# The modulation's weights in two transfers, fewer products of ones, and a new order and new engines for many steps

## What was changed

The modulation's weights come in two transfers: two of six parts (shift and scale of the attention) on ScalarE's queue, the other four on SyncE's, behind x. The product of the first two parts is issued first; that of the others after the second chunk's transposition. The products of ones go from 9 ahead of everything and 12 between the first products to 6 ahead and 5 in the bank of the first key product, before it. Keys of the later three chunks of the first layer are no longer masked in four passes out of the bank by ScalarE, but taken once and masked by GpSimd. ScalarE and VectorE get some of the maskings, shifts, residuals, subtractions and end additions that GpSimd had, VectorE some of ScalarE's takings; ORDER and BANKS are new throughout, with the same products. Branches for steps that this setting doesn't use (EVICTED is empty) are cut here.

```diff
-K_MASKED = {0, 1, 2, 3, 4}
+K_MASKED = {0, 1}
 SGROUPS = [(0,), (1,), (2, 3), (4, 5), (6, 7), (8, 9), (10, 11), (12, 13), (14, 15), (16, 17), (18, 19), (20, 21), (22, 23)]
 TURN_TILED = False
 ZERO_K = (0, 0)
 ZERO_V = (0, 0)
-WARM = 9
-ON = {'adjf': 'act',
+WARM = 6
+FILL = {('k', 0): 5}
+EVICTED = set()
+ON = {'addx': 'pool',
+ 'adjf': 'act',
  'brep': 'act',
  'consts': 'pool',
  'dense': 'pe',
+ 'evict': 'act',
  'exp': 'act',
  'fetch': 'sp',
  'fill': 'pe',
...
  'ya': 'pool',
  'yb': 'pool',
  'zero': 'pool',
- ('shift', (0, 0)): 'dve',
- ('spread', ('k1', 0, 0)): 'pool',
- ('spread', ('k1', 0, 1)): 'pool',
+ ('resid1', 1): 'dve',
+ ('resid2', 2): 'dve',
+ ('shift', (0, 0)): 'pool',
+ ('shift', (0, 1)): 'dve',
+ ('shift', (0, 3)): 'dve',
+ ('shift', (1, 1)): 'dve',
+ ('shift', (1, 2)): 'dve',
+ ('spread', ('k', 2)): 'pool',
+ ('spread', ('k', 3)): 'pool',
+ ('spread', ('k', 4)): 'pool',
+ ('spread', ('k1', 0, 0)): 'dve',
+ ('spread', ('k1', 0, 1)): 'act',
  ('spread', ('k1', 1, 0)): 'pool',
  ('spread', ('k1', 1, 1)): 'pool',
- ('spread', ('k1', 2, 0)): 'pool',
- ('spread', ('k1', 2, 1)): 'pool',
- ('spread', ('k1', 3, 0)): 'pool',
+ ('spread', ('k1', 2, 0)): 'act',
+ ('spread', ('k1', 2, 1)): 'act',
+ ('spread', ('k1', 3, 0)): 'act',
  ('spread', ('k1', 3, 1)): 'pool',
- ('spread', ('v', 0)): 'dve',
- ('spread', ('v', 1)): 'pool',
+ ('spread', ('v', 0)): 'pool',
+ ('spread', ('v', 1)): 'act',
  ('spread', ('v', 2)): 'pool',
- ('spread', ('v', 3)): 'pool',
- ('spread', ('v', 4)): 'pool',
+ ('spread', ('v', 3)): 'act',
+ ('spread', ('v', 4)): 'act',
  ('spread', ('v1', 3, 1)): 'act',
  ('sub', 5): 'pool',
- ('sub', 6): 'pool',
- ('sub', 7): 'pool',
+ ('sub', 6): 'dve',
+ ('sub', 7): 'dve',
  ('sub', 8): 'pool',
  ('sub', 9): 'pool',
  ('sub', 10): 'pool',
  ('sub', 11): 'pool',
- ('sub', 12): 'pool'}
+ ('sub', 12): 'pool',
+ ('ya', 2): 'dve',
+ ('ya', 5): 'dve',
+ ('ya', 7): 'dve',
+ ('yb', 5): 'dve',
+ ('zero', 'vz1a'): 'act'}
...
- 'yT': 'act'}
-BANKS = {('cmod', 1): 0,
- ('cmod', 0): 1,
- ('xnT', 0): 0,
- ('xnT', 1): 0,
- ('v', 0): 1,
- ('k', 0): 2,
- ('q', 0): 3,
- 'qz': 0,
- ('k', 1): 0,
- ('q', 1): 2,
+ 'yT': 'act',
+ (('k', 3), 0): 'dve',
+ (('k1', 0, 0), 0): 'dve',
+ (('k1', 0, 1), 0): 'dve',
+ (('k1', 1, 0), 0): 'dve',
+ (('k1', 1, 1), 0): 'dve',
+ (('q', 1), 0): 'dve',
+ (('q', 3), 0): 'dve',
+ (('q1', 0, 0), 0): 'dve',
+ (('q1', 2, 0), 0): 'dve',
+ (('sbtok', 0), 0): 'dve',
+ (('x2tok', 0), 0): 'dve',
+ (('x2tok', 2), 0): 'dve',
+ (('yT', 3), 0): 'dve'}
...
-ORDER = [('zero', 'v1_ones'), ('ident', 0), ('zero', 'pad'), ('zero', 'v0_ones'), ('masks', 0), ('consts', 0),
- ('zero', 'vz1b'), ('gbias', 0), ('plus1', 0), ('stats', (0, 0)), ('silu', 0), ('dense', ('cmod', 1)),
- ('rstd', (0, 0)), ('dense', ('cmod', 0)), ('sel', 0), ('take', (('cmod', 1), 0)), ('fill', (0, 1)), ('apply', 0),
- ('stats', (0, 1)), ('dense', ('xnT', 0)), ('fill', (1, 8)), ('take', (('cmod', 0), 0)), ('rstd', (0, 1)),
- ('stats', (0, 2)), ('zero', 'vz1a'), ('fetch', 0), ('take', (('xnT', 0), 0)), ('apply', 1), ('fetch', 2),
- ('shift', (0, 0)), ('dense', ('xnT', 1)), ('stats', (0, 3)), ('fetch', 1), ('dense', ('v', 0)),
...
+ORDER = [('zero', 'vz1a'), ('zero', 'pad'), ('consts', 0), ('ident', 0), ('zero', 'v0_ones'), ('zero', 'vz1b'),
+ ('masks', 0), ('gbias', 0), ('plus1', 0), ('stats', (0, 0)), ('rstd', (0, 0)), ('silu', 0), ('dense', ('cmod', 0)),
+ ('sel', 0), ('apply', 0), ('take', (('cmod', 0), 0)), ('dense', ('xnT', 0)), ('stats', (0, 1)),
+ ('take', (('xnT', 0), 0)), ('zero', 'v1_ones'), ('stats', (0, 2)), ('rstd', (0, 1)), ('shift', (0, 0)),
+ ('fetch', 1), ('apply', 1), ('rstd', (0, 2)), ('dense', ('k', 0)), ('stats', (0, 3)), ('fetch', 2),
+ ('dense', ('v', 0)), ('take', (('k', 0), 0)), ('dense', ('xnT', 1)), ('dense', ('cmod', 1)), ('fetch', 0),
+ ('take', (('k', 0), 3)), ('take', (('xnT', 1), 0)), ('take', (('k', 0), 1)), ('rstd', (0, 3)), ('apply', 2),
+ ('take', (('k', 0), 2)), ('dense', ('q', 0)), ('shift', (0, 1)), ('take', (('q', 0), 0)), ('dense', ('xnT', 2)),
+ ('take', (('cmod', 1), 0)), ('apply', 3), ('dense', ('k', 1)), ('dense', ('q', 1)), ('take', (('xnT', 2), 0)),
...
+ ('store', (4, 6)), ('values', 23), ('mult', 11), ('recip', 12), ('ya', 6), ('mult', 12), ('yb', 6), ('ya', 7),
+ ('relu', 6), ('yb', 7), ('store', (6, 7)), ('relu', 7), ('store', (7, 8))]
...
             if stage == "spread":
-                return spread_done[key], 1 if engine_of(stage, key) in ("pool", "dve") else 16 * spread_rows(key)
+                return spread_done[key], 16 * spread_rows(key) if by_transfer(key) else 1
             engine = engine_of(stage, key)
             same = [k for s, k in ORDER if s == stage and engine_of(s, k) == engine]
             return ready[engine, stage], same.index(key) + 1
+
+        def by_transfer(key):
+            return key[0] == "v1" or engine_of("spread", key) == "sp"
 
...
+            if name == "act":
+                for i in range(HI):
+                    ins = engine.activation(to[:, i, :], of, ACT.Copy, scale=mask[:, i:i + 1])
+                return ins
             return engine.tensor_tensor(to, of.unsqueeze(1).broadcast_to([P, HI, n]),
                                         mask.unsqueeze(2).broadcast_to([P, HI, n]), ALU.mult)
...
+            sp.dma_start(w_ada_sb[:, 2 * P:6 * P], w_ada[:, 2 * P:6 * P]).then_inc(ld["ada1"], 16)
             sp.dma_start(w_rest_sb[:, :, :], w_rest.rearrange("p (j o) -> p j o", o=P)).then_inc(ld["rest"], 16)
...
                 for s in fresh("pe", *bank_freed(name)):
                     pe.wait_ge(*s)
+                for i in range(FILL.get(name, 0)):
+                    pe.matmul(ps[:, 0:P], ones[:, :], ones[:, :], start=True, stop=True)
                 if kind == "cmod":
-                    for s in fresh("pe", ("load", "ada"), ("silu", 0)):
+                    for s in fresh("pe", ("load", f"ada{name[1]}"), ("silu", 0)):
                         pe.wait_ge(*s)
                     for j in range(*ADA_PARTS[name[1]]):
                         ins = pe.matmul(ps[:, j * B:(j + 1) * B], w_ada_sb[:, j * P:(j + 1) * P], silu_c[:, :],
...
-            act.dma_start(w_ada_sb[:, :], w_ada).then_inc(ld["ada"], 16)
+            act.dma_start(w_ada_sb[:, 0:2 * P], w_ada[:, 0:2 * P]).then_inc(ld["ada0"], 16)
...
                 elif stage == "spread":
-                    spread(act, "act", key)
+                    if by_transfer(key):
+                        spread(act, "act", key)
+                    else:
+                        masked(act, "act", key).then_inc(spread_done[key], 1)
                     continue
```

## The computation

```python
cmod = silu(c) @ w_ada + b_ada                       # (32, 6*128): shift, scale, gate, twice
x_mod = ln(x) * (1 + scale_msa) + shift_msa
k, q, v = split(x_mod @ w_qkv)                       # 16 heads of 8
y = softmax((q / 8) @ k.T) @ v                       # 32 x 32 for each batch and head
x = x + gate_msa * (y @ w_proj + b_proj)
x = x + gate_mlp * (gelu(mod(ln(x)) @ w_mlp1 + b_mlp1) @ w_mlp2 + b_mlp2)

self_feat = concat(x, cond) @ W_self.T + b_self      # cond is 0 where a row of x sums to 0
out = self_feat
for d in range(2):                                   # both directions of the adjacency, 20 keys
    aff = where(A_d.sum(-1) > 0, q_d @ k_d.T / sqrt(8), -9e15) + A_d @ w_bias + b_bias
    out = out + softmax(aff) @ x[:, :20] @ Wout_d + bout_d
return x + relu(out)
```

## Where the time went without the edit

| what | before |
| --- | --- |
| time, median of 3 (lowest to highest) | 97.79 us (97.25 to 99.44) |
| profiled execution: its time, its span | 97.25 us, 95.5 us |
| TensorE products busy | 83.8 us (88%) |
| VectorE busy | 64.8 us (68%) |
| GpSimd busy | 59.8 us (63%) |
| ScalarE busy | 46.6 us (49%) |
| chain that ended last: TensorE, VectorE, ScalarE's queue, GpSimd | 75%, 10%, 4%, 4% |

### Profiler output for the unedited kernel

How to read it: one execution, slowest core, us unless ns; L and a number is a source line. 1 busy time by engine, 2 the same in 40 slices (tenths; PEclk the granted TensorE clock), 3 DMA queues, 4 the chain that set the end, 5 groups by cost and what they waited for, 6 DMA issues and landing times.

```text
span 95.5 us, 4165 instructions
## 1 busy us (share of the span) xinstructions
PE 83.8 (88%) x1806; PEld 67.5 (71%) x1806; DVE 64.8 (68%) x165; ACT 46.6 (49%) x103; POOL 59.8 (63%) x83
## 2 busy tenths in 40 slices
PE   0999964999999999799999999999999999939800
PEld 0999942587758866658887887787887878728700
DVE  2408989764985989757487500796869989756571
ACT  4600348469845438490805695443436555227400
POOL 6863995509980304548345299658099899876670
PEclk9999999579999999999999999999999999999999
DMA  2899995000000000000000011002000020322021
GB/s 41 221 340 403 331 295 137 7 0 10 0 7 0 7 0 10 0 0 7 3 0 0 10 30 38 7 0 58 16 17 0 21 50 16 93 44 70 0 62 55
DMA packets 3635, 5.75 MB, mean 60 GB/s; under 512 B 705, under 2 KB 2753, under 8 KB 3489
## 3 DMA queue, kind: packets, MB, share of 16 engines
q1 hardware_dynamic: 3352, 5.05, 18.4%
q10 hardware_dynamic: 264, 0.44, 1.4%
HBM read 4.22 MB, written 0.52 MB: 50 GB/s over the span
## 4 chain that ended last, share of the span: by engine, by line
PE 75%; DVE 10%; ACTq 4%; POOL 4%; ACT 3%; issue 2%; POOLq 1%
PE ps_s L965 10%; PE ps_b L887 8%; PE ps_b L893 7%; PE ps_b L867 6%; PE ps_b L820 6%; PE ps_s L927 4%; PE ps_b L1013 4%; PE ps_b L983 4%; ACTq L695 4%; PE ps_b L912 4%; PE ps_b L837 3%; PE ps_b L991 3%; PE ps_b L914 2%; PE ps_b L920 2%; PE ps_s L931 2%
## 5 line engine op out<-in xcount | busy, mean ns | idle before, releaser
L619 POOL TENSOR_TENSOR E<-E,neg_max 128x640 f32<-128x640 f32 x8 | 10.2, 1276 | 5.7 <-DVE neg_max L1337 5.7
L1047 ACT ACTIVATE Kb<-ps_b,head_mask 128x256 f32<-128x256 f32 (+1 forms) x20 | 7.3, 440 | 7.2 <-PE ps_b L867 7.2
L1125 ACT ACTIVATE PT<-ps_b 120x384 f32<-120x384 f32 x16 | 7.4, 490 | 6.9 <-PE ps_b L983 6.8
L723 POOL TENSOR_TENSOR Kb<-k_raw,head_mask 128x640 f32<-128x640 f32 x8 | 9.9, 1259 | 0.2 <-ACT k_raw L1078 0.2
L789 POOL TENSOR_TENSOR rstd<-var_eps,minus_half 128x2 f32<-128x2 f32 (+1 forms) x9 | 5.9, 667 | 6.4 <-DVE var_eps L1159 6.3
L611 POOL TENSOR_TENSOR xT<-gated,xT 128x256 f32<-128x256 f32 x8 | 5.8, 727 | 6.3 <-DVE gated L1200 6.3
L723 POOL TENSOR_TENSOR Vz<-v_raw,quad_mask 128x1152 f32<-128x1152 f32 (+1 forms) x4 | 7.5, 1867 | 3.2 <-DVE v_raw L1192 3.2
L601 POOL TENSOR_TENSOR xm<-xm,cmod 128x256 f32<-128x256 f32 (+1 forms) x8 | 5.2, 648 | 6.0 <-DVE xm L1181 6.0
L887 PE MATMUL ps_b<-xm,w_rest_sb 128*128 128x256 f32 x32 | 8.7, 390 | 0.2
L1200 DVE SCALAR_TENSOR_TENSOR gated<-ps_b,cols,cmod 128x256 f32<-128x256 f32 x8 | 3.9, 481 | 7.1 <-PE ps_b L893 6.4
L1063 ACT ACTIVATE hidden<-ps_b,cols 128x256 f32<-128x256 f32 x16 | 7.1, 473 | 2.7 <-PE ps_b L887 2.5
(11 more groups left out here) (103 smaller groups left out, 199.1 us busy)
## 6 DMA issues: line engine op xcount, KB each, us to landing
w_rest_sb<-in_w_rest SPq DMA_DIRECT2D x1, 1088.0 KB, 7.3
home_a<-in_adj SPq DMA_DIRECT2D x2, 448.0 KB, 10.6
Vz<-v_raw SPq DMA_DIRECT2D x16, 33.8 KB
xT<-in_xT SPq DMA_DIRECT2D x1, 512.0 KB, 8.9
home_a<-in_adj SPq DMA_DIRECT2D x1, 512.0 KB, 11.1
w_ada_sb<-in_w_ada ACTq DMA_DIRECT2D x1, 384.0 KB, 3.0
out<-x_tok SPq DMA_DIRECT2D x3, 128.0 KB, 2.2
x_tok<-in_x_tok SPq DMA_DIRECT2D x1, 256.0 KB, 4.8
```

What stands on the lines that cost most here:

```text
L619: return engine.tensor_tensor(e, e, nm.unsqueeze(3).broadcast_to([P, u, H, M]), ALU.add)
L723: return engine.tensor_tensor(to, of.unsqueeze(1).broadcast_to([P, HI, n]), mask.unsqueeze(2).broadcast_to([P, HI, n]), ALU.mult)
L1047: return act.activation(Kb0[:, part, bs, :], ps_bs, ACT.Copy, scale=head_mask[:, 1, part:part + 1])
L1125: ins = act.activation(PT[0:KR, key % 3, 0:CH, :], ps[0:KR, 0:CH * P].rearrange("p (j t) -> p j t", t=P), ACT.Exp)
```

## Measured

New time over old: 1.0209, so slower.

The changed kernel took 99.72 us, the median of 12 executions (98.72 to 100.82), beside 99.44 us (97.25 to 100.76) for the kernel before. The ratio is 1.0209, 95% interval 1.0143 to 1.0275: slower, though whether by 2% is not decided; by the medians the two kernels differ by only 0.3%. Run again beside another chip's executions of the kernel before, the change gave 1.0236 (1.0127 to 1.0346). The profiled execution took 99.83 us with a span of 98.1 us, where before it was 97.25 and 95.5.

What follows compares the result with a forecast made beforehand. After the opening TensorE was taken to set the time. From 97.8 us: less 1.5 (opening), 1.0 (tail) and 0.3 (GpSimd's subtraction waits), plus 0.3 (ScalarE's new masking waits), giving 95.3 us, range 92.5 to 98.0.

Steps and rivals of the forecast that it cites:

- The opening: Before the first key products: modulation's first two parts and earlier normalising free up to 2.3 us; 1.5 us counted.
- the sum: Forecast total from the kernel before: 97.8 - 1.5 - 1.0 - 0.3 + 0.3 = 95.3 us.
- The clock: TensorE's half clock at 17 to 20 us: denser start may give back 0.5 us, fewer fillers, nothing counted.
- The middle: 20 to 80 us: TensorE busy almost without a gap, no product taken away, so the stretch should stay.
- The tail: Last two blocks' additions in series on GpSimd; the last block's first moves to VectorE beside them, 1 us less.
- the 0.3 us for shorter waits on GpSimd's subtractions: Term of the forecast total: GpSimd's subtractions wait less, 0.3 us saved.
- The stall of ScalarE's queue in the tail: At the end, four transfers spreading the last values take 3.7 us of ScalarE's queue; forecast to remain.
- The strongest way to the other side: First 8 us of real TensorE work at half clock, ScalarE's four-part masks delaying scores: 99.8 us; slower had chance 0.11.

## Review

### Why the prediction was wrong

Forecast was 95.3 us against 97.8, faster by over 2%; measured was slower, 99.72 us, ratio 1.0209 (1.0143 to 1.0275), and even by the medians of twelve executions no faster than the kernel before (99.44 us).

The main cause that the runs show is the late adjacency, the integer table that ScalarE converts to float for the second layer. Cutting the modulation's weights into two transfers made it land about 2 us later. ScalarE's list has its conversion ahead of taking the third chunk's queries and keys, so that ScalarE, and TensorE behind it (1.75 us), stood for it. With the weights in one transfer again and nothing else undone, the conversion began at 15.78 us instead of 17.98, and the span was 96.0 us instead of 98.1. With one transfer, the conversion two steps later and the silu first, and all else of the change kept, the kernel took 97.84 us, ratio 0.9938 (0.9836 to 1.0039), where the changed kernel took 99.49 us, ratio 1.0236 (1.0127 to 1.0346), each beside the kernel before on its own chip; with these two moves but still two transfers it took 99.88 us (median of four). What is left of the change after all this brought no clear gain either: a span of 96.0 us, before 95.5.

- **The opening, counted as 1.5 us earlier: this step failed.** The reasoning was that the first normalising and the modulation's product stood behind the whole transfer of 384 KB. In the kernel before they did not: the weights had landed by 4.2 us, the silu was done at 3.12 us, and the product began at 6.36 us because TensorE was busy with products of ones until then. So the cut answered a wait that was not there: with the silu early, the product began at 4.00 us with two transfers and at 4.01 us with one. The normalising did come 2.8 us earlier (4.90 instead of 7.67 us). But the product also needs the silu, and the same change put a zeroing of 2.36 us with a table load of 1.28 us ahead of it on ScalarE: it ran at 6.21 us instead of 2.89. Five of the products of ones, counted as nothing, then stood before the first key products, which began at 11.04 us (before 10.45) although their input was ready at 9.50 us; no run took these away. I read the moved zeroing as load on an idle engine and did not look at what stood behind it in that engine's list. The Trainium skill, "ScalarE: Activation LUTs", section "What ACT_TABLE_LOAD costs", gives 1283 ns for such a load, and the trace agrees with 1.28 us.
- **The adjacency's landing was missing from the sum.** ScalarE could convert its second part at 17.98 us, where before it was 15.94. With the weights in one transfer it was 15.78 us; with two transfers both on ScalarE's queue it stayed at 17.80. With the silu alone put first, TensorE's stop grew to 4.63 us and the third chunk's products began at 19.81 us, as late as in the changed kernel (19.64): two waits in series, of which the second swallows what the first gives back. With the conversion alone moved behind the keys, TensorE's stop went, but in that trace the products before it had run as slowly as at half clock until 17.2 us; beside a trace of the changed kernel with the same slow products the span was only 0.5 us shorter (97.3 and 97.8 us).
- **The clock, counted as nothing, was so only behind the opening.** Before, 17 to 20 us were granted 0.50, the lower of the two levels (1.2 of 2.4 GHz), after 14 to 17 us in which TensorE worked 1.31 us of 3; after, 20 to 24 us were granted 0.57, after 17 to 20 us with 1.25 us of 3. That is about 1.5 us lost before (half of 2.98 us) and 1.7 us after (0.43 of 4 us): the same loss, moved 3 us on. But the first real products became slower, which the sum had at nothing: the products of ones ahead of the first keys took 0.25 us each, twice the 0.12 us of the kernel before at a granted 1.00, and TensorE stayed so slow until 13.3 us in one trace and 17.2 us in another, where before only products of ones ran like this, until 6.5 us. TensorE had stood 2.37 us for the silu ahead of this; what more products of ones would have changed was not tested.
- **The middle, counted as unchanged, nearly was.** From 24 us to the end TensorE was idle 7.5 us, before 7.2 us. That a faster opening would have been kept whole is not so: with one transfer the score products of the third chunk began 3.84 us earlier and the span was 2.1 us shorter, with VectorE busy 6.93 of the 7 us from 17 to 24. That VectorE is what paces this stretch was not shown: the run meant to decide it spent its lead at half clock.
- **The tail, counted as 1 us less: this step failed.** It took the addition at 91.29 us for the last block's first one. That was the block ahead; the last block's started at 92.23 us, 0.10 us after the multiplication it needs, so VectorE could take away little more than 0.10 us. From the start of the last reciprocal to the end of the last step it took 2.15 us (93.97 to 96.12), before 2.21 us (91.33 to 93.54). From the MLP's second product to the end of the span it was 52.6 us, before 52.2: neither the 1 us nor the 0.3 us for shorter waits on GpSimd's subtractions shows. The stall of ScalarE's queue in the tail stayed, as forecast (3.60 us of transfers at 84.12 us, 4.04 us at 81.31 before).
- **The strongest way to the other side** had been half clock over the first products and ScalarE's four-part masks holding up the scores, 99.8 us. The first half came true, but it does not make the loss: with one transfer, the later conversion and the early silu the granted clock was 0.50 to 0.52 from 8 to 17 us, and that execution still took 97.75 us. ScalarE did hold up the products, but by waiting in order for a transfer. That 99.8 us came so near is in good part luck.

What stays open is why the cut costs 2 us, and how much each of the three parts (the transfer, the conversion's place, the silu's) is worth alone in time: single parts were seen in one to three comparable executions each, mostly on different chips. With one transfer and the later conversion, but the late silu kept, TensorE had no such stop, and yet five of six executions took 98.94 to 99.90 us; so the stop alone does not set the time.

### What to carry to other kernels

In an engine that works through one list in order, a step that waits for a transfer holds up all that stands behind it: place it by the latest landing, and look at what stands behind every step that a change moves to an engine, however idle the engine is. Moving work ahead of such a wait only makes the wait longer, so undo waits in series together, or the test of one shows nothing. Before a transfer is made smaller or earlier, read from the trace that the step behind it waits for it and not for its own engine. After a change to the first transfers, read the landing of the last ones.

### What the runs showed of the hardware

Cutting 384 KB into 128 and 256 KB delayed the last transfers of the burst, by about 2 us where the conversion waited for them, with the same bytes in all. From issue to landing, the adjacency's two transfers of 448 KB took 11.8 to 13.2 us in six traces with the cut and 10.4 to 11.4 in four without. Between the changed kernel and the one that differs by the one transfer alone it is 12.7 and 10.5 us, and for the largest load (1088 KB) 8.9 and 7.2, while the 192 KB of the first layer's weights, issued early, landed sooner with the cut (3.6 and 4.5 us). Where the conversion waited for the adjacency, it started at 17.98, 18.16, 18.25, 17.80 and 18.10 us in five traces with the cut, and at 15.94 and 15.78 us in two without. The pages count 3778 packets after and 3635 before. From 5 to 8 us the transfers moved 240 to 299 GB/s with the cut, and 338 to 374 without. On which queue the larger part was issued made no difference. The Trainium skill, "DMA: Bandwidth & Descriptors", section "Issuing engines are not separate DMA queues", says that all run on the same 16 engines and interleave; the run with both parts on ScalarE's queue (17.80 us) agrees.

The rows of busy time show a granted clock of 1.00 also ahead of a trace's first clock record. How fast TensorE was there is read from its products: in the kernel before 0.23 us for each product of ones ahead of that record (18 in 4.21 us) and 0.12 us behind it (16 in 1.95 us), in the changed kernel 0.25 us as late as 8.75 to 11 us.
